# A graph network's update stage: two elementwise products take turns on two engines, and one contraction's weights in another order

## The chip, the cores and the metric

One core of one Trainium2 chip runs the whole program. The metric is device time in microseconds (us) of that core, the median of three runs. The core's engines are TensorE (PE in the profile, its weight loads PEld), VectorE (DVE), ScalarE (ACT), GpSimd (POOL) and SyncE (SP, which here issues DMAs).

## What is computed

Two message-passing layers on 6250 nodes and 206250 edges. The change is in the last stage alone, the node update of the second layer, a tensor product of every node's features `x` with its aggregated messages `a`:

```python
out0 = (jnp.einsum('eu,ev,uvw->ew', x0, y0, w000) + INV_SQRT3 * jnp.einsum('euk,evk,uvw->ew', x1, y1, w110)) / np.sqrt(fan0)
out1 = (jnp.einsum('eu,evk,uvw->ewk', x0, y1, w011) + jnp.einsum('euk,ev,uvw->ewk', x1, y0, w101)) / np.sqrt(fan1)
...
u0, u1 = _tp(x0, x1, a0, a1, wu000, wu011, wu101, wu110)
ud0, ud1 = _lin(x0, x1, lu0, lu1)
return node_features + _merge(u0 + ud0, u1 + ud1)
```

Here `x0` and `a0` have 64 scalar channels, `x1` and `a1` have 32 channels of 3 components, and everything is float32.

## The kernel before, in words

Earlier stages write the transposed node features and sums to DRAM tables X0, X1, A0, A1. `update_nodes` then walks over 14 blocks of 448 nodes (`B`); a **body** is two blocks (`hb` = 0, 1), and there are 7 bodies. A block takes 8 **steps** (`q`), 112 in all. In a step one group of four channels of `x` is treated; `s` counts the steps, `n` the 16 of a body.

For each block SP loads node-wise rows (`ND`, `NV`) and `A0`, `A1`, which hold the sums repeated over groups of four partitions (L1462 to L1466). For each step it loads into a ring of four slots of `REP` the four channels of the step, repeated over the 128 partitions in 32 groups: two rows of X0, three of X1 and three of A1 (L1472 to L1474). It issues step `s` when step `s-4` is done with its products (L1470, L1471).

The products of a step are:

- `Z0`, on VectorE (L1515): X0 rows times A0, 4 x 448 elements per partition, both operands in SBUF.
- `Z1`, on GpSimd (L1493): X1 rows times A1, 3 x 448 elements, both operands in SBUF.
- `ZC`, two instructions on VectorE (L1521): a PSUM bank times three rows of `REP`, 3 x 448 elements each. The banks `pC` and `pB` come from TensorE, which contracts w101 with a0 and w011 with x0 for this step (`inner`, L1572 and L1573). The first is multiplied by the X1 rows, the second by the A1 rows.

TensorE's `outer` (L1587, L1590) then adds the step up: 7 matmuls of `Z0` and `Z1` into `pU0`, 6 of `ZC` into `pU1` by the 0/1 matrix `fold`. Each float32 matmul stands as two records in the trace, so that 14 and 12 are counted. At a block's end come l0 and l1 (L1593, L1596), and ScalarE copies `pU0` and `pU1` out (L1548, L1549). From the second body on, TensorE also turns one tile of the body before back into node rows (`turn`, L1612, L1613) after each of its steps 1 to 7, and VectorE adds the residual (L1534).

TensorE's order in a body is written out by hand: `inner(0)`, and then for each step `inner(n+1)`, `outer(n)` and perhaps a `turn`. The first `inner` of a body therefore stands behind the last `outer` of the body before. `Z0`, `Z1`, `ZC` and the banks are doubled.

What orders the engines is semaphores. `Z0` of step s and `Z1` of step s both start when the rows are there and `used` says that `outer(s-2)` is done (L1514, L1492); nothing orders the two against each other. `outer(s)` waits for `z_ready` (the second `ZC`) and `z1_ready` (`Z1`); `inner(s+1)` for `z_ready` of step s; the first `ZC` for both banks.

Of the kernel before, what the change touches and what calls it, by code (L numbers as in the profile page):

```python
# [6 lines left out]
ALU = mybir.AluOpType  # L7
# [49 lines left out]
def wait_from(eng, sem, value):  # L57

    if not (isinstance(value, int) and value < 1):
        eng.wait_ge(sem, value)  # L60
# [1325 lines left out]
def update_nodes(nc, io, scratch, RES, out):  # L1386
# [5 lines left out]
    with ExitStack() as ctx:  # L1392
# [5 lines left out]
        l0, l1 = sb("u_l0", [S, S]), sb("u_l1", [96, V])  # L1398
        fold = sb("u_fold", [P, V])
        both = sb("u_both", [P, S])  # L1400
# [4 lines left out]
        A1 = sb("u_a1", [P, 2, 3, B])  # L1405
        REP = sb("u_rep", [P, RING, 8, B])
        Z0 = sb("u_z0", [P, 2, 4, B])
# [12 lines left out]
        rep_in = [sem(f"u_rep_in{k}") for k in range(RING)]  # L1420
        bc_done, z_ready, z1_ready, used = sem("u_bc"), sem("u_z"), sem("u_z1"), sem("u_used")
        u_done, u_ready, o_done, out_ready, out_out = sem("u_done"), sem("u_ready"), sem("u_o"), sem("u_out_ready"), sem("u_out")
# [7 lines left out]
        def _(sp):  # L1430
# [5 lines left out]
            for k in range(3):  # L1436
                sp.dma_start(l1[V * k:V * k + V, :], io["lu1"]).then_inc(w_in, 16)
            sp.dma_start(fold[:, :], io["fold"]).then_inc(w_in, 16)
            sp.dma_start(both[:, :], io["both"]).then_inc(w_in, 16)
# [17 lines left out]
            def body(i):  # L1457
                for hb in range(2):
                    block = bass.ds(2 * i + hb, 1)

                    wait_from(sp, used, QS * (2 * i + hb - 1))
                    sp.dma_start(ND[0:S, hb, :], parts_in_rows("X0", block)).then_inc(nd_in[hb], 16)  # L1462
                    sp.dma_start(ND[S:P, hb, :], parts_in_rows("A0", block)).then_inc(nd_in[hb], 16)
                    sp.dma_start(NV[:, hb, :], parts_in_rows("X1", block)).then_inc(nd_in[hb], 16)
                    sp.dma_start(flat(A0[:, hb, :, :]), quad("A0", block)).then_inc(nd_in[hb], 16)
                    sp.dma_start(flat(A1[:, hb, :, :]), quad("A1", block)).then_inc(nd_in[hb], 16)  # L1466
                    for q in range(QS):
                        s = 2 * QS * i + QS * hb + q
                        slot = (QS * hb + q) % RING
                        wait_from(sp, z_ready, s - 3)  # L1470
                        wait_from(sp, z1_ready, s - 3)  # L1471
                        sp.dma_start(flat(REP[:, slot, 6:8, :]), repeat("X0", q, block)).then_inc(rep_in[slot], 16)  # L1472
                        sp.dma_start(flat(REP[:, slot, 0:3, :]), repeat("X1", q, block)).then_inc(rep_in[slot], 16)
                        sp.dma_start(flat(REP[:, slot, 3:6, :]), repeat("A1", q, block)).then_inc(rep_in[slot], 16)  # L1474

            iterate(sp, NIT, body)

        def rep_loaded(eng, i, hb, q):
            n = QS * hb + q
            eng.wait_ge(rep_in[n % RING], 16 * 3 * (2 * QS // RING * i + n // RING + 1))  # L1480

        @blk.gpsimd
        def _(pool):
            def body(i):
                for hb in range(2):
                    for q in range(QS):
# [11 lines left out]
        def _(dve):  # L1498
# [6 lines left out]
            def body(i):  # L1505
                for hb in range(2):
                    for q in range(QS):
# [3 lines left out]
                        if q == 0:  # L1511
                            dve.wait_ge(nd_in[hb], 16 * 5 * (i + 1))
                        rep_loaded(dve, i, hb, q)
                        wait_from(dve, used, s - 1)  # L1514
                        nc.vector.tensor_tensor(  # L1515
                            Z0[:, k, :, :].rearrange("p (j v) n -> p j v n", j=2),
                            rep[:, 6:8, :].unsqueeze(2).to_broadcast([P, 2, 2, B]),
                            A0[:, hb, :, :].unsqueeze(1).to_broadcast([P, 2, 2, B]), ALU.mult)
                        dve.wait_ge(bc_done, 2 * s + 2)  # L1519
                        for m, (bank, r) in enumerate(((pC[k], 0), (pB[k], 3))):  # L1520
                            last = nc.vector.tensor_tensor(  # L1521
                                ZC[:, k, m, :, :], bank[:, :].unsqueeze(1).to_broadcast([P, 3, B]),
                                rep[:, r:r + 3, :], ALU.mult)
                        last.then_inc(z_ready, 1)
# [37 lines left out]
        def _(pe):  # L1562
# [12 lines left out]
            def outer(i, hb, q):  # L1575
# [12 lines left out]
                for m in range(2):  # L1588
                    for c in range(3):
                        last = nc.tensor.matmul(pU1[V * c:V * c + V, :], fold[:, :], ZC[:, k, m, c, :],  # L1590
                                                start=(q == 0 and m == 0), stop=False, skip_group_check=True)
# [280 lines left out]
def layout(x, src, dst, edge_attr_4, edge_attr_64, node_vec1, **w):  # L1872
# [39 lines left out]

    f["wu011"] = c(w["L1_gnn_wu011"].reshape(S, 8, 4, V).transpose(0, 1, 3, 2).reshape(S, 8 * P))

# [14 lines left out]
    f["carry_col"] = np.broadcast_to(f["carry_lane"].T, (P, P)).copy()  # L1929
    f["fold"] = (lane // 4 == np.arange(V)[None, :]).astype(np.float32)  # L1930
    f["both"] = (lane % S == np.arange(S)[None, :]).astype(np.float32)
# [20 lines left out]
```

## Time and profile before

| what | value |
|---|---|
| median of 3 runs | 6040.54 us (6028.5 to 6046.73) |
| the profiled execution, its own time | 6050.99 us |
| its span, first to last instruction | 6048.8 us |
| busy: PE / DVE / POOL / ACT | 4314.7 / 4492.4 / 3623.4 / 774.3 us |
| moved by DMA | 1220.14 MB |
| update stage, first `inner` to the end | 5268.33 to 6048.8 us |

Busy shares are averages over stages that have different limits; only the last eighth of the span is the update stage. A row of the timeline gives start, duration, engine, line, operation, output <- inputs, the number of records merged in it, and in brackets the idle time before it with what ended that. Rows that stand behind each other on one engine overlap a little, since a duration reaches to the write's end.

### The profile page before, as it was taken

To read this page: it belongs to the slowest core of one execution; us is meant where nothing else is said; L and a number is where in the kernel's file an instruction comes from. 1 tells how busy PE (TensorE), PEld (TensorE's weight loads), DVE (VectorE), ACT (ScalarE), POOL (GpSimd) and SP (SyncE) were. 2 spreads that over 40 slices of the span, in tenths; PEclk is the share of its full clock that TensorE was granted. 3 is DMA by queue.
4 is the path that set the end of the run, shared out by engine and by line. 5 is a ranking of instruction groups with operands and counts; after the bars stand their busy time and mean duration, and the time that the engine had idled before them with its cause. 6 is when DMAs were issued, how large, how long until landed. Compare 5 with 4: busy or idle time off the path is not lost. (4 is left out here: it accounts for less than half of the span.)

```text
span 6048.8 us, 108132 instructions
## 1 busy us (share of the span) xinstructions
PE 4314.7 (71%) x29270; PEld 2751.1 (45%) x29270; DVE 4492.4 (74%) x12526; ACT 774.3 (13%) x2216; POOL 3623.4 (60%) x3384
## 2 busy tenths in 40 slices
PE   7387788777878786865565555555556567699998
PEld 4144444444444445645554455554555467432322
DVE  6367767777677774568888888888888833389998
ACT  1011111111111113421111111111111100000000
POOL 0377777777777772037777777777777700164443
PEclk9999999999999996555556655656555599899999
DMA  4365565555555554355555555555555599898886
GB/s 171 104 189 181 177 189 180 188 181 179 187 178 182 187 177 146 133 164 171 172 168 170 172 172 172 173 173 172 172 172 172 157 398 421 325 321 305 290 301 230
DMA packets 517441, 1220.14 MB, mean 202 GB/s; under 512 B 111577, under 2 KB 299947, under 8 KB 491549
## 3 DMA queue, kind: packets, MB, share of 16 engines
q1 hardware_dynamic: 296164, 895.13, 44.0%
q0 software_dynamic: 158672, 282.68, 15.9%
q10 hardware_dynamic: 62514, 41.13, 2.3%
q8 instruction: 56, 0.92, 0.1%
q14 instruction: 35, 0.28, 0.0%
HBM read 841.85 MB, written 376.76 MB: 201 GB/s over the span
## 5 line engine op out<-in xcount | busy, mean ns | idle before, releaser
L1098 POOL DMA_INDIRECT m_table<-e_ms,e_rows x1616 | 1648.3, 1020 | 559.5 <-issue 541.0
L522 POOL DMA_INDIRECT e_g<-h_table,e_src x1616 | 1575.5, 975 | 497.3 <-issue 476.9
L98 DVE TENSOR_TENSOR e_pr<-e_pW,e_g 128x128 f32<-128x128 f32 (+1 forms) x4848 | 1042.7, 293 | 589.0 <-DMA e_g<-h_table,e_src 467.1
L1140 PE MATMUL e_pM<-e_yw,e_oh 128*128 128x160 f32 x3232 | 920.8, 462 | 34.3 <-issue 24.6
L1131 PE MATMUL e_pR<-e_ahead,e_below 128*128 128x100 f32 x808 | 277.1, 442 | 876.8 <-DVE e_ahead L1167 876.8
L1140 PEld LDWEIGHTS e_pM<-e_yw,e_oh 128*128 128x128 f32 x3232 | 808.1, 315 | 56.2 <-issue 48.3
L601 PE MATMUL e_pW<-e_fc,e_hid 128*128 128x448 f32 x1616 | 752.5, 593 | 0.0
L1131 PEld LDWEIGHTS e_pR<-e_ahead,e_below 128*128 128x128 f32 x808 | 184.5, 284 | 1034.1 <-DVE e_ahead L1167 729.4
L1493 POOL TENSOR_TENSOR u_z<-u_rep,u_a 128x1344 f32<-128x1344 f32 x112 | 373.2, 3333 | 407.1 <-PE u_pU L1590 283.3
L614 PE MATMUL e_pS<-e_pr,e_st 128*32 128x160 f32 x12928 | 536.0, 306 | 9.9 <-DVE e_pr L98 9.2
L614 PEld LDWEIGHTS e_pS<-e_pr,e_st 128*32 128x32 f32 x12928 | 378.4, 111 | 326.6 <-issue 241.2
L1120 ACT ACTIVATE e_ms<-e_pM 128x640 f32<-128x640 f32 x404 | 284.0, 703 | 1882.9 <-PE e_pM L1140 1882.9
L592 PE MATMUL e_pH<-e_es,e_fc 128*128 128x512 f32 x404 | 264.4, 741 | 343.1 <-DMA e_es<-in_es 339.4
L1167 DVE TENSOR_TENSOR e_ahead<-e_ahead,e_bin 128x100 f32<-128x100 f32 x1616 | 424.3, 263 | 64.5
L601 PEld LDWEIGHTS e_pW<-e_fc,e_hid 128*128 128x128 f32 x1616 | 328.1, 210 | 297.9 <-issue 282.1
L1587 PE MATMUL u_pU<-u_z,u_w 128*64 128x448 f32 x1568 | 365.5, 552 | 56.6 <-DVE u_zc L1521 53.9
L1515 DVE TENSOR_TENSOR u_z<-u_rep,u_a 128x1792 f32<-128x1792 f32 x112 | 376.3, 3360 | 37.3 <-DMA u_rep<-a_table 21.9
L1291 PE MATMUL n_pS<-n_mb,n_oh 128*64 128x160 f32 x3724 | 277.4, 309 | 109.2 <-DVE n_oh L1272 109.2
L1174 DVE SCALAR_TENSOR_TENSOR e_oh<-e_rel,e_node,e_attr 128x512 f32<-128x512 f32 x404 | 302.0, 748 | 55.5 <-DMA e_attr<-in_attr_row 54.3
L1272 DVE TENSOR_TENSOR n_oh<-n_mb,n_lanes 128x1216 f32<-128x1216 f32 x98 | 139.7, 1425 | 254.7 <-DMA n_mb<-m_table 254.7
L1291 PEld LDWEIGHTS n_pS<-n_mb,n_oh 128*64 128x64 f32 x3724 | 260.6, 141 | 124.6 <-DVE n_oh L1272 91.5
L550 ACT ACTIVATE e_w<-e_pS 128x160 f32<-128x160 f32 x404 | 122.5, 303 | 1366.9 <-DMA t_table<-e_w 1265.9
(182 smaller groups left out, 5293.2 us busy)
## 6 DMA issues: line engine op xcount, KB each, us to landing
m_table<-e_zero SPq DMA_DIRECT2D x100, 1529.5 KB
n_mb<-m_table SPq DMA_DIRECT2D x98, 1529.5 KB
e_rel<-rel_row SPq DMA_DIRECT2D x202, 512.0 KB
e_attr<-in_attr_row SPq DMA_DIRECT2D x202, 500.0 KB
u_rep<-x_table SPq DMA_DIRECT2D x112, 672.0 KB
u_rep<-a_table SPq DMA_DIRECT2D x112, 672.0 KB
e_es<-in_es SPq DMA_DIRECT2D x202, 256.0 KB
u_rep<-x_table SPq DMA_DIRECT2D x112, 448.0 KB
```

Of the source, the lines that this page charges most:

```text
L98: mult = lambda o, a, b: nc.vector.tensor_tensor(o, a, b, ALU.mult)
L522: nc.gpsimd.indirect_dma_start(G[:, 2 * k + g, t, :], None, scratch["H0"], bass.IndirectOffsetOnAxis(ap=src[:, k, tile:tile + 1], axis=0)) ...
L601: nc.tensor.matmul(pW[pair][:, :], hid[:, k, P * pair:P * pair + P], fc2[:, :], start=True, stop=True).then_inc(w_done, 1)
L614: last = nc.tensor.matmul(pS[g][WIN * c:WIN * c + WIN, :], ST[:, k, GT * g + t, c, :], taken(pr, c), start=(t == 0), stop=False, skip_grou ...
L1098: nc.gpsimd.indirect_dma_start(scratch["M"], bass.IndirectOffsetOnAxis(ap=rows[:, j, t:t + 1], axis=0), MS[:, j, t, :], None).then_inc(sen ...
L1131: nc.tensor.matmul(pR[g][:, 0, :], below[:, :], AHEAD[:, g, GT, :], start=True, stop=True)
L1140: last = nc.tensor.matmul(pM[g][:, t // 2, D * (t % 2):D * (t % 2) + D], OH[:, g, P * t:P * t + P], YW[:, k, g, :], start=True, stop=True)
L1167: nc.vector.tensor_tensor(AHEAD[:, g, t + 1, :], AHEAD[:, g, t, :], BIN[:, g, t, :], ALU.add).then_inc(ahead_ready, 1)
L1291: last = nc.tensor.matmul(pS[n % 2][HALF * b:HALF * b + HALF, :], OH[:, n % 2, b, q, :], MB[:, n % SLOTS, b, q, 0:D], start=(q == 0), stop ...
L1493: nc.gpsimd.tensor_tensor(Z1[:, n % 2, :, :], REP[:, n % RING, 0:3, :], A1[:, hb, :, :], ALU.mult).then_inc(z1_ready, 1)
L1515: nc.vector.tensor_tensor(Z0[:, k, :, :].rearrange("p (j v) n -> p j v n", j=2), rep[:, 6:8, :].unsqueeze(2).to_broadcast([P, 2, 2, B]), A ...
L1587: nc.tensor.matmul(pU0[half, :], w, z, start=(j < 2), stop=(j >= 7 * QS - 2), skip_group_check=True)
```

## The change

The 5 replicated rows: the A1 rows are no longer loaded per step. The weights wu011 are laid out so that step `q` gives in `pB`, for partition 4v + r, output channel w = 4q + r of input channel v, and not output channel w of input channel 4q + r. The second `ZC` then multiplies by `A1`, which is in SBUF for the whole block, and its fold matrix depends on `q` (8 of them, beside the old one for the first `ZC`). Per step SP issues two loads and not three.

The turns: a new semaphore `z0_ready` is raised by `Z0`; GpSimd's `Z1` of step s waits for `Z0` of step s, and VectorE's `Z0` of step s waits for `Z1` of step s-1.

```diff
-        fold = sb("u_fold", [P, V])
+        fold = sb("u_fold", [P, QS + 1, V])
...
-        REP = sb("u_rep", [P, RING, 8, B])
+        REP = sb("u_rep", [P, RING, 5, B])
...
-                        sp.dma_start(flat(REP[:, slot, 6:8, :]), repeat("X0", q, block)).then_inc(rep_in[slot], 16)
+                        sp.dma_start(flat(REP[:, slot, 3:5, :]), repeat("X0", q, block)).then_inc(rep_in[slot], 16)
                         sp.dma_start(flat(REP[:, slot, 0:3, :]), repeat("X1", q, block)).then_inc(rep_in[slot], 16)
-                        sp.dma_start(flat(REP[:, slot, 3:6, :]), repeat("A1", q, block)).then_inc(rep_in[slot], 16)
...
-            eng.wait_ge(rep_in[n % RING], 16 * 3 * (2 * QS // RING * i + n // RING + 1))
+            eng.wait_ge(rep_in[n % RING], 16 * 2 * (2 * QS // RING * i + n // RING + 1))
...
                         wait_from(pool, used, s - 1)
+                        pool.wait_ge(z0_ready, s + 1)
                         nc.gpsimd.tensor_tensor(Z1[:, n % 2, :, :], REP[:, n % RING, 0:3, :], A1[:, hb, :, :], ALU.mult).then_inc(z1_ready, 1)
...
                         wait_from(dve, used, s - 1)
+                        wait_from(dve, z1_ready, s)
                         nc.vector.tensor_tensor(
                             Z0[:, k, :, :].rearrange("p (j v) n -> p j v n", j=2),
-                            rep[:, 6:8, :].unsqueeze(2).to_broadcast([P, 2, 2, B]),
-                            A0[:, hb, :, :].unsqueeze(1).to_broadcast([P, 2, 2, B]), ALU.mult)
+                            rep[:, 3:5, :].unsqueeze(2).to_broadcast([P, 2, 2, B]),
+                            A0[:, hb, :, :].unsqueeze(1).to_broadcast([P, 2, 2, B]), ALU.mult).then_inc(z0_ready, 1)
                         dve.wait_ge(bc_done, 2 * s + 2)
-                        for m, (bank, r) in enumerate(((pC[k], 0), (pB[k], 3))):
+                        for m, (bank, by) in enumerate(((pC[k], rep[:, 0:3, :]), (pB[k], A1[:, hb, :, :]))):
                             last = nc.vector.tensor_tensor(
-                                ZC[:, k, m, :, :], bank[:, :].unsqueeze(1).to_broadcast([P, 3, B]),
-                                rep[:, r:r + 3, :], ALU.mult)
+                                ZC[:, k, m, :, :], bank[:, :].unsqueeze(1).to_broadcast([P, 3, B]), by, ALU.mult)
...
-                        last = nc.tensor.matmul(pU1[V * c:V * c + V, :], fold[:, :], ZC[:, k, m, c, :],
+                        last = nc.tensor.matmul(pU1[V * c:V * c + V, :], fold[:, q if m else QS, :], ZC[:, k, m, c, :],
...
-    f["wu011"] = c(w["L1_gnn_wu011"].reshape(S, 8, 4, V).transpose(0, 1, 3, 2).reshape(S, 8 * P))
+    f["wu011"] = c(w["L1_gnn_wu011"].reshape(S, V, 8, 4).transpose(0, 2, 1, 3).reshape(S, 8 * P))
...
-    f["fold"] = (lane // 4 == np.arange(V)[None, :]).astype(np.float32)
+    f["fold"] = np.concatenate([lane % 4 + 4 * q == np.arange(V)[None, :] for q in range(8)] + [lane // 4 == np.arange(V)[None, :]],
+                               1).astype(np.float32)
```

On VectorE the looped body before, its last two steps (`u_z` is Z0 or Z1, `u_zc` is ZC, `u_rep` and `u_a` the operands; REGISTER_ALU and ISA rows are the sequencer's own):

```order
L1515 TENSOR_TENSOR u_z<-u_rep,u_a 128x1792
L1519 ISA
L1521 TENSOR_TENSOR u_zc<-u_pC,u_rep 128x1344
L1521 TENSOR_TENSOR u_zc<-u_pB,u_rep 128x1344
L1515 TENSOR_TENSOR u_z<-u_rep,u_a 128x1792
```

The same place with the change:

```order
L60 REGISTER_ALU
L1516 TENSOR_TENSOR u_z<-u_rep,u_a 128x1792
L1520 ISA
L1522 TENSOR_TENSOR u_zc<-u_pC,u_rep 128x1344
L1522 TENSOR_TENSOR u_zc<-u_pB,u_a 128x1344
L60 REGISTER_ALU
L1516 TENSOR_TENSOR u_z<-u_rep,u_a 128x1792
```

The order of the products is unchanged; the second `ZC` reads `u_a`, and each `Z0` has one register instruction more ahead of it, for the new wait's count.

On SP, at the end of the block's loads in the first body, before:

```order
L1466 DMA u_a<-a_table 128x1x1344
L1472 DMA u_rep<-x_table 128x1x896
L1473 DMA u_rep<-x_table 128x1x1344
L1474 DMA u_rep<-a_table 128x1x1344
L1472 DMA u_rep<-x_table 128x1x896
L1473 DMA u_rep<-x_table 128x1x1344
```

And with the change:

```order
L1466 DMA u_a<-a_table 128x1x1344
L1472 DMA u_rep<-x_table 128x1x896
L1473 DMA u_rep<-x_table 128x1x1344
L1472 DMA u_rep<-x_table 128x1x896
L1473 DMA u_rep<-x_table 128x1x1344
```

One load of three per step is gone; nothing is moved past another queue. TensorE's order is the same in both.

## Rows read from the trace of the kernel before

**Rows 1.** Stretches: us, busy of PE PEld DVE ACT POOL, PE clock, DMA share, GB/s.

```profile
5284.00:5313.00 29.00, 29.00 (x155) 8.89 (x154) 24.79 (x15) 0.00 (x0) 24.50 (x5) 1.00 0.93 293
5476.00:5585.00 109.00, 100.24 (x524) 32.33 (x522) 105.14 (x55) 1.94 (x4) 48.10 (x16) 1.00 0.88 301
```

**Rows 2.** Groups by line in 5272 to 6036 us: busy, mean ns | idle before.

```profile
L1515 DVE TENSOR_TENSOR u_z<-u_rep,u_a 128x1792 f32<-128x1792 f32 x112 | 376.3, 3360 | 37.3 <-DMA u_rep<-a_table 21.9 <-PE u_pU L1590 15.1
...
L1587 PE MATMUL u_pU<-u_z,u_w 128*64 128x448 f32 x1568 | 365.5, 552 | 56.6 <-DVE u_zc L1521 53.9 <-ACT u_u L1549 1.2
```

**Rows 3.** Timeline, body 0: a step in which VectorE's product comes first.

```profile
5290.08 2.02 DVE L1515 TENSOR_TENSOR u_z<-u_rep,u_a 128x1792 f32<-128x1792 f32 x1 [0.77 <-PE u_pU L1590]
5290.12 4.90 POOL L1493 TENSOR_TENSOR u_z<-u_rep,u_a 128x1344 f32<-128x1344 f32 x1 [0.82 <-PE u_pU L1590]
...
5293.49 1.55 DVE L1521 TENSOR_TENSOR u_zc<-u_pB,u_rep 128x1344 f32<-128x1344 f32 x1
...
5295.82 2.03 DVE L1515 TENSOR_TENSOR u_z<-u_rep,u_a 128x1792 f32<-128x1792 f32 x1 [0.78 <-PE u_pU L1590]
```

**Rows 4.** Timeline, body 2: a step in which GpSimd's product comes first.

```profile
5558.71 3.04 POOL L1493 TENSOR_TENSOR u_z<-u_rep,u_a 128x1344 f32<-128x1344 f32 x1 [3.85 <-PE u_pU L1590]
...
5559.60 4.03 DVE L1515 TENSOR_TENSOR u_z<-u_rep,u_a 128x1792 f32<-128x1792 f32 x1
...
5565.02 1.54 DVE L1521 TENSOR_TENSOR u_zc<-u_pB,u_rep 128x1344 f32<-128x1344 f32 x1
...
5566.62 3.22 PE L1587 MATMUL u_pU<-u_z,u_w 128*64 128x448 f32 x14 [1.08 <-DVE u_zc L1521]
```

**Rows 5.** Timeline, TensorE: first `inner` of bodies 1 and 6, last `outer`.

```profile
5373.45 0.61 PE L1572 MATMUL u_pC<-u_nd,u_wbc 64*128 64x448 f32 x1 [0.32 <-PE u_pU L1596]
...
5924.36 0.64 PE L1572 MATMUL u_pC<-u_nd,u_wbc 64*128 64x448 f32 x1 [0.78 <-PE u_pU L1596]
...
6028.54 3.22 PE L1587 MATMUL u_pU<-u_z,u_w 128*64 128x448 f32 x14 [1.12 <-DVE u_zc L1521]
```

**Rows 6.** Timeline, TensorE: `outer(7)`, `outer(8)` of body 0, `outer(0)` of body 1.

```profile
5319.52 3.22 PE L1587 MATMUL u_pU<-u_z,u_w 128*64 128x448 f32 x14
...
5327.32 3.19 PE L1587 MATMUL u_pU<-u_z,u_w 128*64 128x448 f32 x14
...
5377.59 3.22 PE L1587 MATMUL u_pU<-u_z,u_w 128*64 128x448 f32 x14 [2.37 <-DVE u_zc L1521]
```

**Rows 7.** Timeline, TensorE, body 2: a `turn`, then `outer(7)` and `outer(8)`.

```profile
5497.74 0.43 PE L1612 MATMUL u_pO<-u_both,u_u 128*128 128x64 f32 x2
...
5498.35 0.64 PE L1572 MATMUL u_pC<-u_nd,u_wbc 64*128 64x448 f32 x1
...
5532.16 3.22 PE L1587 MATMUL u_pU<-u_z,u_w 128*64 128x448 f32 x14
...
5540.92 1.35 PE L1587 MATMUL u_pU<-u_z,u_w 128*64 128x448 f32 x6 [0.20 <-ACT u_u L1549]
```

**Rows 8.** Timeline, TensorE: `outer(15)` of body 3, `inner(0)` and `outer(0)` of body 4.

```profile
5697.16 3.22 PE L1587 MATMUL u_pU<-u_z,u_w 128*64 128x448 f32 x14 [1.12 <-DVE u_zc L1521]
...
5704.61 0.64 PE L1572 MATMUL u_pC<-u_nd,u_wbc 64*128 64x448 f32 x1 [0.82 <-PE u_pU L1596]
...
5708.85 1.35 PE L1587 MATMUL u_pU<-u_z,u_w 128*64 128x448 f32 x6 [2.47 <-DVE u_zc L1521]
```

**Rows 9.** Stretches, as rows 1: the first 14 matmuls of bodies 3 and 6.

```profile
5597.20:5602.10 4.90, 4.88 (x17) 1.43 (x18) 4.75 (x3) 0.00 (x0) 0.00 (x0) 0.65 0.73 185
...
5928.60:5933.50 4.90, 4.89 (x17) 1.52 (x20) 4.74 (x3) 0.00 (x0) 0.00 (x0) 0.65 0.72 256
```

**Rows 10.** Timeline, the stage's start: first `inner`, first `Z0`.

```profile
5268.33 1.08 PE L1572 MATMUL u_pC<-u_nd,u_wbc 64*128 64x448 f32 x1 [36.47 <-DMA u_a<-a_table]
...
5272.73 2.03 DVE L1515 TENSOR_TENSOR u_z<-u_rep,u_a 128x1792 f32<-128x1792 f32 x1 [13.88 <-DMA u_rep<-a_table]
```

**Rows 11.** DMA issues in 5200 to 6049 us: count and size.

```profile
u_rep<-a_table SPq DMA_DIRECT2D x112, 672.0 KB
```

More of the change, by code:

```diff
@@ L1420, in update_nodes @@
         rep_in = [sem(f"u_rep_in{k}") for k in range(RING)]
-        bc_done, z_ready, z1_ready, used = sem("u_bc"), sem("u_z"), sem("u_z1"), sem("u_used")
+        bc_done, z0_ready, z_ready, z1_ready, used = sem("u_bc"), sem("u_z0"), sem("u_z"), sem("u_z1"), sem("u_used")
         u_done, u_ready, o_done, out_ready, out_out = sem("u_done"), sem("u_ready"), sem("u_o"), sem("u_out_ready"), sem("u_out")
@@ L1437, in _ @@
                 sp.dma_start(l1[V * k:V * k + V, :], io["lu1"]).then_inc(w_in, 16)
-            sp.dma_start(fold[:, :], io["fold"]).then_inc(w_in, 16)
+            sp.dma_start(fold[:, :, :].rearrange("p a b -> p (a b)"), io["fold"]).then_inc(w_in, 16)
             sp.dma_start(both[:, :], io["both"]).then_inc(w_in, 16)
```

## The prediction, made before the changed kernel was run

> **What bounds the kernel now.** I read the page first, then the groups by line of the update stage, the timeline of single steps, the busy time by stretch, and last the chain of waits. Only the update stage, 5268 us to the end, is touched; the rest stays.
>
> In a step, TensorE, VectorE and GpSimd form a ring. Two modes of it stand in the trace. In body 0 `Z0` starts 0.04 us ahead of `Z1` [rows 3]: `Z0` takes 2.02 us, and `Z1` shows 4.90, that is, 2.02 of standing still and 2.88 of work. In body 2 GpSimd is ahead [rows 4]: `Z1` takes 3.04 and `Z0` 4.03, since it ends 2.02 us after the 2.88th us of `Z1` (5558.71 + 2.88 + 2.02 = 5563.61; it ends at 5563.63). So the two products exclude each other: the later one waits for the whole of the earlier, whichever it is. `ZC`, with one operand in PSUM, does not take part: in body 0 it runs in 1.55 us with `Z1` beside it, in body 2 in 1.54 [rows 3, 4].
>
> What the modes cost is seen on TensorE. In the first mode it is busy for 29.00 of 29.00 us, and a step takes 5.74 us (5290.08 to 5295.82) [rows 1, 3]. VectorE has 0.78 us to spare there and waits for TensorE. In the second mode VectorE runs without a gap, with about 2 us of this `Z0` spent on waiting, and TensorE waits 1.08 us for the `ZC` behind it [rows 4]; in body 2 it is busy for 100.24 of 109 us [rows 1]. Over the stage `Z0` has a mean of 3360 ns where it needs 2020, and `outer` waits 53.9 us for `ZC` [rows 2]. So bodies 1 to 6 are bound by VectorE, because it loses the race to GpSimd, and body 0 is bound by TensorE.
>
> **The change, part by part.**
>
> *The turns.* `Z1` now starts after `Z0` and never holds it up within a step, and `Z0` of the next step comes after `Z1`. That is the first mode by force, so all bodies should run at body 0's pace. The new ring of `Z0`, `Z1` and two handoffs takes 2.02 + 3.04 + 2h. No row shows a handoff from VectorE to GpSimd or back. From below the nearest is `ZC` to TensorE, 0.06 us (5565.02 + 1.54 to 5566.62) [rows 4]; from above I take the 0.20 us that `outer(8)` stands behind ScalarE [rows 7]. I take 0.1, since all these are releases by semaphore: 5.26 us. Even with 0.20 it is 5.46, below 5.74. Queued behind `Z0`'s new wait on VectorE are `ZC` and, in seven steps a body, the residual sum; `inner` and `outer` wait for `ZC`. VectorE's own work in a step is 2.02 + 1.55 + 1.55, at most 5.12 us, again below 5.74. Behind `Z1` nothing is queued but the next `Z1`; `outer(s)` waits for it, but stands behind `inner(s+1)`, which waits for `ZC` of the same step, done at 5.1 us, so that `Z1` at 5.2 is not late. So TensorE sets the pace.
>
> *A body at that pace*, from `inner(0)` to the next `inner(0)`:
> - From `inner(0)` to `outer(0)` 4.14 us (5373.45 to 5377.59), seven steps of 5.74 to `outer(7)`, 40.18, and from there to the next `inner(0)` 53.93 (5319.52 to 5373.45): 98.25 us [rows 3, 5, 6].
> - Six turns of 0.61 us (5497.74 to 5498.35) and the seventh, at the block's end, where `outer(7)` to `outer(8)` takes 8.76 us (5532.16 to 5540.92) and not the 7.80 of body 0 (5319.52 to 5327.32): 3.66 + 0.96 = 4.62 us [rows 6, 7].
> - In the loop TensorE's pause ahead of `inner(0)` is 0.82 us, not 0.32, and from there to `outer(0)` it is 4.24 us (5704.61 to 5708.85), not 4.14: 0.6 us [rows 5, 8].
>
> That is 103.45 us; body 1, which is written out once more before the loop, I put at 103.1. Bodies 1 to 5 took 550.91 us (5373.45 to 5924.36) [rows 5]; they would take 103.1 + 4 x 103.45 = 516.9: 34.0 us less. Body 6 took 104.18 us from its `inner(0)` to its last `outer` [rows 5] and would take 103.45 less the 7.45 from `outer(15)` to the next `inner(0)` (5697.16 to 5704.61) [rows 8], 96.0: 8.2 less. Together 42.2.
>
> From this I take back 3.4 us. Twice, in bodies 3 and 6, the first 14 matmuls of a body take 4.9 us, not 3.22, at a granted clock of 0.65: in part at 1.2 GHz and not at 2.4 [rows 6, 9]. TensorE had paused ahead of them, as at every body's start (2.47 us in body 4, [rows 8]), for `ZC`, which waits for `inner(0)`. The change leaves that pause. It passes without a loss in other bodies, so I keep the two dips: 38.8 us. The Trainium skill, page "TensorE: Matmul & The Clock Gate", section "What's actually happening", says that the clock follows how busy the array has been; with fewer pauses inside the bodies both dips would then go, and the sum would be 42.2. The rows show only the pause that stays, so the sum goes by them.
>
> *Five rows for eight.* The 112 loads of 672 KB go [rows 11], about 77 MB. Inside the bodies this is worth nothing by itself, as body 0 ran at TensorE's pace with all eight rows; but it is the cover of the first part. Body 2 moved 301 GB/s at a share of 0.88 [rows 1]. At 103.45 us the old loads would need 301 x 109/103.45 = 317 GB/s, a share of 0.93; without 16 x 0.688 MB a body, it is 211 GB/s and a share near 0.6. At the stage's start the first `Z0` comes 4.40 us after the first `inner` [rows 10], behind three loads; with two, 5/8 of the bytes, 1.65 us less. The bigger `fold`, 128 KB more, costs 0.3 at the same rate: 1.3 us gained.
>
> *The weights' order, and `ZC` reading `A1`.* TensorE has the same matmuls and weight loads, and `ZC` the same shapes: nothing. One register instruction more per step on VectorE and some on GpSimd run while the engine works or waits: nothing, and 0.1 us a step would still fit in the 0.78 to spare.
>
> **The sum**: 38.8 + 1.3 = 40.1 us. The profiled execution's 6050.99 us (span 6048.8) would be 6010.9. It lies 10.45 above the median; the median 6040.54 becomes 6000.4, 0.66% less.
>
> **The rivals.**
> - *The turns become the bound* (slower). If a handoff takes long, the ring of 5.06 + 2h sets the step. A body has 14 steps that count, 8 without a turn (5.74) and 6 with one (6.35); body 0 has 14 of 5.74. With a ring of c above 6.35 the loss over the stage is 6 x (8 (c - 5.74) + 6 (c - 6.35)) + 14 (c - 5.74); it eats up the 40.1 us at c = 6.37, h = 0.66. With h = 1.0, c is 7.06 and the loss some 107 us: 6108. For it: no row shows such a handoff, and the wait that hid GpSimd's start behind the held product is gone. Against: all releases shown are 0.06 to 0.20. The Trainium skill, page "Perfetto Trace Analysis", section "GPSIMD Engine Instruction", warns that a GpSimd span is unreliable and its spacing is to be used; a `Z1` longer than its row would act like h. Here VectorE's held product bounds it from outside at 2.88 us, so the trace speaks against that danger. Chance 0.05.
> - *Half of it.* With h = 0.5 the ring is 6.06, only steps without a turn lose, 62 x 0.32 = 20 us: 6020. For and against as above. Chance 0.10.
> - *Something else is late next.* If TensorE's 53.9 us of waiting [rows 2] merely change their releaser, to `Z1` or a load, nothing is gained: 6040. Against: body 0, where TensorE never waits, with more DMA work than the change leaves. Chance 0.05.
> - The forecast itself: 0.80.
>
> **How the numbers follow.** About 0.3% (18 us) is what a measurement of this kernel can tell from no change. The forecast and most of the half gain lie beyond it: faster 0.87. What is left of the half gain and the third rival: same 0.08. The first: slower 0.05. The forecast's own ends: with no dip left 5997, with a dip in all six bodies and nothing at the start 6008.5, and the median's own scatter of 6 to 12 us around that. With the half gain taken in, 5988 to 6020.
>
> **What would show it.** Right: `Z0` at 2.02 us in all 112, some 226 us busy; `Z1` at 3.04 and released by `Z0`; `Z0`'s idle time ended by `outer`, L1590; `inner(0)` to `inner(0)` 103 to 104 us in bodies 1 to 5; body 0 within 2 us of its 105.1; `ZC` unchanged; the stage's DMA share near 0.6; `outer`'s wait for `ZC` down to some 15 to 20 us, at the bodies' starts. Wrong: `Z0` released by `Z1` in most steps, with a step over 5.74 us, or `outer` waiting for `Z1`; or steps of 5.74 us with a total that did not fall, which would put the loss into another stage.

## The result, and the profile after

The kernel with the change takes 6021.94 us (median of 20 runs, 5998.12 to 6045.1); 20 runs of the kernel before, the three of the prediction among them, have a median of 6059.03 us (6028.5 to 6089.44). The ratio is 0.9941, 95% interval 0.9924 to 0.9958: 37.1 us less, where 40.1 were forecast. The absolute time lies 1.94 us above the top of the range, 6020, and 21.5 above the forecast 6000.4.

The two profiled executions place the gain:

| profiled execution, us | before | after | difference |
|---|---|---|---|
| start of the program to the first `inner` | 5268.33 | 5272.24 | +3.9 |
| update stage: first `inner` to the end | 780.5 | 741.8 | -38.6 |
| body 0, `inner(0)` to the next `inner(0)` | 105.12 | 103.57 | -1.55 |
| bodies 1 to 5 | 550.91 | 520.08 | -30.83 |
| body 6, to the end of the program | 124.42 | 118.16 | -6.26 |
| its own time, all in all | 6050.99 | 6015.84 | -35.15 |

The page of the kernel after, the engines' busy time and then the DMA total:

```profile
PE 4278.7 (71%) x29270; PEld 2726.9 (45%) x29270; DVE 4349.6 (72%) x12526; ACT 774.3 (13%) x2216; POOL 3597.6 (60%) x3384
...
DMA packets 501312, 1143.19 MB, mean 190 GB/s; under 512 B 109656, under 2 KB 298154, under 8 KB 475420
```

VectorE has as many instructions as before and is busy for 142.8 us less. The groups by line of the update stage say which (the line answers to [rows 2]):

```profile
L1587 PE MATMUL u_pU<-u_z,u_w 128*64 128x448 f32 x1568 | 366.9, 555 | 20.7 <-DVE u_zc L1522 14.7 <-POOL u_z L1493 4.8 <-ACT u_u L1549 1.2
L1493 POOL TENSOR_TENSOR u_z<-u_rep,u_a 128x1344 f32<-128x1344 f32 x112 | 342.1, 3054 | 403.3 <-DVE u_z L1516 403.3
L1516 DVE TENSOR_TENSOR u_z<-u_rep,u_a 128x1792 f32<-128x1792 f32 x112 | 226.8, 2025 | 127.9 <-PE u_pU L1590 94.5 <-PEq L1601 20.2 <-DMA u_rep<-x_table 11.9
L1522 DVE TENSOR_TENSOR u_zc<-u_pC,u_rep 128x1344 f32<-128x1344 f32 x112 | 173.7, 1551 | 37.1 <-PE u_pB L1573 37.1
...
L1522 DVE TENSOR_TENSOR u_zc<-u_pB,u_a 128x1344 f32<-128x1344 f32 x112 | 173.3, 1548 | 0.0
```

`Z0` fell from a mean of 3360 ns to 2025: 149.5 us of standing still that had counted as VectorE's busy time are gone. `outer`'s wait for `ZC` fell from 53.9 to 14.7 us. All of GpSimd's idle time now ends with `Z0`. Of `Z0`'s 127.9 us of idle time 94.5 end with `outer`, and 1.4, in four of the 112 steps, with `Z1`.

The timeline after, the same places as in [rows 4, 8, 10], in order of time:

```profile
5272.24 1.08 PE L1572 MATMUL u_pC<-u_nd,u_wbc 64*128 64x448 f32 x1 [35.81 <-DMA u_a<-a_table]
...
5274.99 2.02 DVE L1516 TENSOR_TENSOR u_z<-u_rep,u_a 128x1792 f32<-128x1792 f32 x1 [11.87 <-DMA u_rep<-x_table]
...
5375.81 0.61 PE L1572 MATMUL u_pC<-u_nd,u_wbc 64*128 64x448 f32 x1 [0.33 <-PE u_pU L1596]
...
5557.85 2.03 DVE L1516 TENSOR_TENSOR u_z<-u_rep,u_a 128x1792 f32<-128x1792 f32 x1 [0.78 <-PE u_pU L1590]
5558.52 3.22 PE L1587 MATMUL u_pU<-u_z,u_w 128*64 128x448 f32 x14
...
5559.96 3.05 POOL L1493 TENSOR_TENSOR u_z<-u_rep,u_a 128x1344 f32<-128x1344 f32 x1 [2.68 <-DVE u_z L1516]
...
5561.26 1.55 DVE L1522 TENSOR_TENSOR u_zc<-u_pB,u_a 128x1344 f32<-128x1344 f32 x1
...
5563.59 2.03 DVE L1516 TENSOR_TENSOR u_z<-u_rep,u_a 128x1792 f32<-128x1792 f32 x1 [0.78 <-PE u_pU L1590]
...
5691.58 4.91 PE L1587 MATMUL u_pU<-u_z,u_w 128*64 128x448 f32 x14 [2.48 <-DVE u_zc L1522]
...
5895.89 0.64 PE L1572 MATMUL u_pC<-u_nd,u_wbc 64*128 64x448 f32 x1 [0.77 <-PE u_pU L1596]
```

In the kernel before, `outer` started in the same part of body 2 at these times, and the next time at 5566.62 [rows 4]:

```profile
5553.76 3.22 PE L1587 MATMUL u_pU<-u_z,u_w 128*64 128x448 f32 x14 [1.08 <-DVE u_zc L1521]
...
5559.73 3.22 PE L1587 MATMUL u_pU<-u_z,u_w 128*64 128x448 f32 x14 [0.17 <-DVE u_zc L1521]
```

A step takes 5.74 us (5557.85 to 5563.59) in body 2, where the kernel before had needed 5.97 us from `outer` to `outer` in one step and 6.89 in the next. The handoff from `Z0` to `Z1` is 0.08 us (5557.85 + 2.03 = 5559.88, `Z1` at 5559.96), as in all steps of bodies 1 to 6; in the 16 of body 0 it is 0.15 to 0.18. `outer` no longer waits ahead of 5558.52. Most of the gain lies in steps without a `turn`: from `outer(8)` to `outer(15)` body 2 takes 39.18 us and took 44.55, from `outer(0)` to `outer(7)` 43.85 and 44.94. Bodies 1 to 5 take 104.0 us on average (5375.81 to 5895.89).

Stretches, with the columns of [rows 1]: body 2 of the kernel before as a whole; then, of the kernel after, body 2 as a whole and `outer(0)` of bodies 3, 4, 5 and 6:

```profile
5482.97:5592.98 110.01, 100.41 (x525) 32.51 (x525) 105.72 (x55) 2.32 (x6) 48.94 (x17) 1.00 0.88 301
...
5478.70:5582.20 103.50, 99.69 (x525) 32.52 (x525) 80.94 (x55) 2.26 (x6) 48.88 (x16) 1.00 0.68 214
...
5586.40:5591.40 5.00, 4.95 (x17) 1.61 (x20) 4.78 (x3) 0.00 (x0) 3.04 (x1) 0.66 0.69 219
5691.50:5696.50 5.00, 4.92 (x17) 1.52 (x20) 4.81 (x3) 0.00 (x0) 3.03 (x1) 0.66 0.70 181
5796.70:5799.90 3.20, 3.19 (x17) 1.12 (x20) 3.20 (x3) 0.00 (x0) 1.32 (x1) 1.00 0.58 178
5900.10:5905.10 5.00, 4.96 (x17) 1.64 (x20) 4.77 (x3) 0.00 (x0) 3.03 (x1) 0.66 0.63 229
```

TensorE is busy for 99.69 of 103.5 us of body 2, VectorE for 80.94 (before: 100.41 and 105.72 of 110.01). In bodies 3, 4 and 6 `outer(0)` runs at a granted clock of 0.66, in part at 1.2 GHz, as it did twice before [rows 9]; in body 5 it has 1.00 and takes 3.2 us.

### The profile page after: what moved, and what is told of

It is laid out like the page before. It is cut to its first block and busy times, and to the rows that moved or that the text cites. A ratio compares the mean times of both kernels' runs of the same rounds, so it can differ in the third digit from the quotient of the medians.

```text
span 6014.1 us, 108108 instructions
## 1 busy us (share of the span) xinstructions
PE 4278.7 (71%) x29270; PEld 2726.9 (45%) x29270; DVE 4349.6 (72%) x12526; ACT 774.3 (13%) x2216; POOL 3597.6 (60%) x3384
## 5 line engine op out<-in xcount | busy, mean ns | idle before, releaser
L1098 POOL DMA_INDIRECT m_table<-e_ms,e_rows x1616 | 1651.2, 1022 | 574.9 <-issue 555.6
L522 POOL DMA_INDIRECT e_g<-h_table,e_src x1616 | 1578.0, 976 | 497.5 <-issue 473.8
L1493 POOL TENSOR_TENSOR u_z<-u_rep,u_a 128x1344 f32<-128x1344 f32 x112 | 342.1, 3054 | 403.3 <-DVE u_z L1516 403.3
L1587 PE MATMUL u_pU<-u_z,u_w 128*64 128x448 f32 x1568 | 366.9, 555 | 20.7 <-DVE u_zc L1522 14.7
L1516 DVE TENSOR_TENSOR u_z<-u_rep,u_a 128x1792 f32<-128x1792 f32 x112 | 226.8, 2025 | 127.9 <-PE u_pU L1590 94.5
```

What stands on the lines that cost most here:

```text
L522: nc.gpsimd.indirect_dma_start(G[:, 2 * k + g, t, :], None, scratch["H0"], bass.IndirectOffsetOnAxis(ap=src[:, k, tile:tile + 1], axis=0)) ...
L1098: nc.gpsimd.indirect_dma_start(scratch["M"], bass.IndirectOffsetOnAxis(ap=rows[:, j, t:t + 1], axis=0), MS[:, j, t, :], None).then_inc(sen ...
L1587: nc.tensor.matmul(pU0[half, :], w, z, start=(j < 2), stop=(j >= 7 * QS - 2), skip_group_check=True)
```

## The experiments

The theory: VectorE had lost the race to GpSimd, and forcing `Z0` ahead of `Z1` is the gain; the three rows fewer do nothing in the bodies. The main rivals were that the lighter loads are the gain or its condition, that any fixed order would do, and that the turns themselves hold the step. "Stage" is always the time from the first `inner` to the end. All of it in one table, from the profiled execution of each kernel:

| kernel | first `inner` at | stage | bodies 1 to 5, mean | mean of `Z0`, ns |
|---|---|---|---|---|
| before | 5268.33 | 780.5 | 110.2 | 3360 |
| after | 5272.24 | 741.8 | 104.0 | 2025 |
| e1_turns_only | 5279.97 | 746.6 | 104.4 | 2025 |
| e2_rows_only | 5279.64 | 778.6 | 110.1 | 3367 |
| e3_pool_wait_only | 5282.74 | 744.8 | 104.4 | 2027 |
| e4_gpsimd_first | 5295.11 | 809.3 | 112.5 | 2025 |
| e5_dve_wait_only | 5253.37 | 788.2 | 110.5 | 3501 |
| e6_longer_z1 | 5260.30 | 777.8 | 108.2 | 2024 |
| e7_inner_ahead | 5265.71 | 722.5 | 100.8 | 2025 |
| e8_before_inner_ahead | 5273.16 | 757.8 | 106.4 | 3331 |
| e9_change_again | 5274.31 | 744.9 | 104.4 | 2024 |
| e10_inner_ahead_again | 5271.23 | 723.1 | 100.8 | 2025 |

### Each part alone: e1_turns_only and e2_rows_only

The kernel before, with the two waits and none of the rest:

```diff
+                        pool.wait_ge(z0_ready, s + 1)
                         nc.gpsimd.tensor_tensor(Z1[:, n % 2, :, :], REP[:, n % RING, 0:3, :], A1[:, hb, :, :], ALU.mult).then_inc(z1_ready, 1)
...
                         wait_from(dve, used, s - 1)
+                        wait_from(dve, z1_ready, s)
...
-                            A0[:, hb, :, :].unsqueeze(1).to_broadcast([P, 2, 2, B]), ALU.mult)
+                            A0[:, hb, :, :].unsqueeze(1).to_broadcast([P, 2, 2, B]), ALU.mult).then_inc(z0_ready, 1)
```

> The kernel before with the two new waits alone: 8 replicated rows and three loads a step, old weights' order. Order theory (the gain is that Z0 never waits for Z1's hold of the operand path; the smaller load is only cover): Z0 2.02 us in all 112, bodies 1 to 5 at 103 to 106 us, update stage from the first inner to the end 742 to 750 us (780.5 before, 741.8 with the whole change), so about 35 us less in total. Load theory (the gain comes from a third less data per step): stage 775 to 785 us, no gain. If the old loads cannot keep the faster pace, Z0 shows idle time ended by the loads and the stage lies between, 750 to 770.

The changed kernel without the two waits (five rows, the weights' order and the bigger `fold` stay):

```diff
-                        pool.wait_ge(z0_ready, s + 1)
...
-                        wait_from(dve, z1_ready, s)
...
-                            A0[:, hb, :, :].unsqueeze(1).to_broadcast([P, 2, 2, B]), ALU.mult).then_inc(z0_ready, 1)
+                            A0[:, hb, :, :].unsqueeze(1).to_broadcast([P, 2, 2, B]), ALU.mult)
```

> The changed kernel without the two waits: 5 rows, two loads a step, new weights' order. Order theory: Z0 and Z1 race as before, Z1 first in most steps of bodies 1 to 6, Z0 mean 3.2 to 3.5 us, bodies 109 to 112 us, stage 775 to 782 us, total within 5 us of before. Load theory: stage near 742 us.

Measured: the turns alone 6020.21 us (10 runs) against 6063.54 (19 runs of the kernel before), ratio 0.9944 [0.9917, 0.9972]; the rows alone 6059.08 us (10 runs), ratio 0.9997 [0.9969, 1.0024]. The turns' groups by line, and then 100 us of its body 2:

```profile
L1589 PE MATMUL u_pU<-u_z,u_w 128*64 128x448 f32 x1568 | 370.0, 559 | 22.4 <-DVE u_zc L1523 14.7 <-POOL u_z L1494 6.4 <-ACT u_u L1551 1.2
...
L1517 DVE TENSOR_TENSOR u_z<-u_rep,u_a 128x1792 f32<-128x1792 f32 x112 | 226.8, 2025 | 149.2 <-PE u_pU L1592 92.7 <-DMA u_rep<-a_table 37.4 <-PEq L1603 17.7
...
5480.00:5580.00 100.00, 96.47 (x500) 31.35 (x498) 76.72 (x54) 1.94 (x4) 45.87 (x16) 0.98 0.90 313
```

The same two views of the rows alone:

```profile
L1585 PE MATMUL u_pU<-u_z,u_w 128*64 128x448 f32 x1568 | 365.4, 552 | 54.9 <-DVE u_zc L1520 52.7 <-ACT u_u L1547 1.2
...
L1514 DVE TENSOR_TENSOR u_z<-u_rep,u_a 128x1792 f32<-128x1792 f32 x112 | 377.1, 3367 | 32.3 <-PE u_pU L1588 16.9 <-DMA u_rep<-x_table 11.9 <-PEq L1599 3.5
...
5480.00:5580.00 100.00, 91.87 (x482) 29.98 (x481) 95.11 (x51) 1.94 (x4) 43.05 (x15) 1.00 0.62 197
```

What follows: the turns carry the gain by themselves. The rows alone lower the DMA share to 0.62 and leave `outer`'s wait for `ZC` at 52.7 us. Nor are they a cover that the turns need: with eight rows the DMA engines moved 313 GB/s at a share of 0.90 and bodies 1 to 5 took 104.4 us on average, as in e9, which has five. `Z0` did wait 37.4 us for loads of A1 rows there. 14.7 of it stands ahead of the first `Z0`, and body 0 is 1.6 us longer than in e9; the rest falls into VectorE's spare time and hardly reaches TensorE, whose waits are those of the kernel after but for 1.6 us more for `Z1`.

### One wait, and the other order: e3, e4, e5

Without VectorE's wait:

```diff
                         wait_from(dve, used, s - 1)
-                        wait_from(dve, z1_ready, s)
```

> The changed kernel without VectorE's wait for Z1 of the step before; GpSimd still waits for Z0 of the same step. Order theory: the wait left out is never the last to end (Z1 ends 5.2 us after Z0's start, TensorE releases after 5.74), so Z0 stays at 2.02 to 2.1 us and the stage within 3 us of 741.8. Rival (both turns are needed): Z1 of one step still runs when Z0 of the next begins, Z0 mean over 2.2 us, stage over 750.

Measured in one run: 6029.36 us, stage 744.8. The line of `Z0`:

```profile
L1515 DVE TENSOR_TENSOR u_z<-u_rep,u_a 128x1792 f32<-128x1792 f32 x112 | 227.0, 2027 | 131.0 <-PE u_pU L1589 98.0 <-PEq L1600 20.7 <-DMA u_rep<-x_table 12.2
```

The longest `Z0` is 2.24 us, in the second step of the stage; no other is over 2.04. So the wait that was left out is not quite "never the last to end", as the expectation had it: in the kernel after it ends last in four steps, for 0.4 us at most. It is worth nothing to the stage, which is that of e9 (744.9), the changed kernel itself. GpSimd's wait alone makes the order.

Turns as well, but GpSimd first in every step:

```diff
-                        pool.wait_ge(z0_ready, s + 1)
+                        wait_from(pool, z0_ready, s)
...
-                        wait_from(dve, z1_ready, s)
+                        dve.wait_ge(z1_ready, s + 1)
```

> The changed kernel with the turns the other way round: Z0 of a step waits for Z1 of the same step, Z1 for Z0 of the step before. Order theory: this is the mode that bodies 1 to 6 had before, now in body 0 too: VectorE stands still by 1 to 2 us a step (as idle time ended by Z1, with Z0 at 2.02), bodies 109 to 113 us, body 0 about 110 to 115 with its start, stage 780 to 800 us. Rival (any fixed order removes the loss, since neither product then stands at the lock): stage near 742.

Measured in one run: 6106.25 us, stage 809.3, above the 780 to 800 that were expected for it. By line:

```profile
L1587 PE MATMUL u_pU<-u_z,u_w 128*64 128x448 f32 x1568 | 365.9, 553 | 84.2 <-DVE u_zc L1522 82.7 <-ACT u_u L1549 1.2
...
L1516 DVE TENSOR_TENSOR u_z<-u_rep,u_a 128x1792 f32<-128x1792 f32 x112 | 226.8, 2025 | 202.4 <-POOL u_z L1493 202.4
```

`Z0` has its 2025 ns here too. The time that it had spent standing still in its own row is idle time now, 202.4 us of it behind `Z1`, and `ZC` is later still: TensorE waits 82.7 us for it. So a short `Z0` is not what counts, nor that the order is fixed, but that VectorE's product comes first. That the stage came out above the forecast has a place: body 0, all in the good order before, took 121.67 us and not 105.12, 16.6 of the 29 us.

The third: GpSimd's wait taken out and VectorE's left in.

```diff
-                        pool.wait_ge(z0_ready, s + 1)
...
-                            A0[:, hb, :, :].unsqueeze(1).to_broadcast([P, 2, 2, B]), ALU.mult).then_inc(z0_ready, 1)
+                            A0[:, hb, :, :].unsqueeze(1).to_broadcast([P, 2, 2, B]), ALU.mult)
```

> The changed kernel without GpSimd's wait for Z0 of the same step; VectorE still waits for Z1 of the step before. Order theory: this wait does not set which of the two products of one step comes first, so Z1 is ahead again in most steps of bodies 1 to 6, Z0 mean 3.2 to 3.5 us, stage 775 to 782 us, as with no turns at all (778.6). Rival (either wait alone breaks the locked-in order): stage 742 to 750.

Measured in one run: 6043.4 us, stage 788.2; the line of `Z0`:

```profile
L1515 DVE TENSOR_TENSOR u_z<-u_rep,u_a 128x1792 f32<-128x1792 f32 x112 | 392.1, 3501 | 25.3 <-DMA u_rep<-x_table 11.9 <-PE u_pU L1589 9.9 <-issue 2.0
```

VectorE's wait by itself gains nothing: `Z0` shows 3501 ns, since nothing keeps the `Z1` of its own step from coming first. The stage lies above the 775 to 782 us that were expected; body 0, where GpSimd is ahead from the second block on, took 111.34 us and not 105.12, which is most of it. The total hides that in part: its first `inner` starts at 5253.37, 15 us ahead of the kernel before's, in code that is the same but for the load of `fold`, and its stage is 7.7 us longer.

### Turns that are too long: e6_longer_z1

GpSimd multiplies one row more, 448 elements, into a spare tile that nothing reads, ahead of each `Z1`:

```diff
+        SPARE = sb("u_spare", [P, B])
...
                         pool.wait_ge(z0_ready, s + 1)
+                        nc.gpsimd.tensor_tensor(SPARE[:, :], REP[:, n % RING, 0, :], A1[:, hb, 0, :], ALU.mult)
```

> The changed kernel with one more GpSimd product of 448 elements ahead of each Z1 (into a spare tile that nobody reads), which lengthens GpSimd's turn by about 1 us. Ring theory (Z0, Z1 and two handoffs of about 0.1 us bound the step once they are longer than TensorE's 5.74): ring near 6.3 us, so steps without a turn go from 5.74 to 6.1 to 6.4 us, steps with a turn stay at 6.35, VectorE waits for Z1 in most steps, stage 765 to 785 us. Rival (there is more slack in the doubled buffers than the ring says): stage 741 to 750.

Measured in one run: stage 777.8, inside the 765 to 785 that were expected; 6039.95 us in all. By line, and then the timeline of a step without a turn:

```profile
L1589 PE MATMUL u_pU<-u_z,u_w 128*64 128x448 f32 x1568 | 368.7, 558 | 51.6 <-POOL u_z L1495 35.7 <-DVE u_zc L1524 14.7 <-ACT u_u L1551 1.2
...
L1518 DVE TENSOR_TENSOR u_z<-u_rep,u_a 128x1792 f32<-128x1792 f32 x112 | 226.7, 2024 | 162.7 <-POOL u_z L1495 112.7 <-PE u_pU L1592 21.0 <-PEq L1603 16.6
...
5661.38 2.02 DVE L1518 TENSOR_TENSOR u_z<-u_rep,u_a 128x1792 f32<-128x1792 f32 x1 [1.33 <-POOL u_z L1495]
5663.48 1.14 POOL L1494 TENSOR_TENSOR u_spare<-u_rep,u_a 128x448 f32<-128x448 f32 x1 [2.14 <-DVE u_z L1518]
...
5664.58 3.04 POOL L1495 TENSOR_TENSOR u_z<-u_rep,u_a 128x1344 f32<-128x1344 f32 x1
...
5667.66 2.03 DVE L1518 TENSOR_TENSOR u_z<-u_rep,u_a 128x1792 f32<-128x1792 f32 x1 [1.32 <-POOL u_z L1495]
5667.77 3.19 PE L1589 MATMUL u_pU<-u_z,u_w 128*64 128x448 f32 x14 [0.46 <-POOL u_z L1495]
```

This is the rival "the turns become the bound", made on purpose. The step is 6.28 us (5661.38 to 5667.66), the sum of its three products and the handoffs. By the rival's formula, with c = 6.28, the loss is 6 x 8 x 0.54 + 14 x 0.54 = 33.5 us; the stage is 36.0 longer than after, and 32.9 longer than that of e9, which has as many starts of a body at the lowered clock (four) as this run. Steps with a turn stay near 6.35. The handoff back, from `Z1` to `Z0`, is 0.04 us here (5664.58 + 3.04 = 5667.62, `Z0` at 5667.66). With it the ring of the change itself is 2.02 + 0.08 + 3.05 + 0.04 = 5.19 us, so that some 0.5 us of room is left, and a GpSimd product 1.1 us longer gives nearly everything back.

### The pause that stays: e7, e8, e9, e10

The change leaves a pause of 2.5 us of TensorE at each body's start, where `inner(0)` stands behind the last `outer` and `outer(0)` waits for the `ZC` behind it. In e7 and e10 (one kernel, run twice) the `inner(0)` of the next body stands ahead of `outer(15)`, as every other `inner` does:

```diff
-            def body(i):
+            def body(i, more=True):
...
-                inner(i, *steps[0])
...
                         inner(i, *steps[n + 1])
+                    elif more:
+                        inner(i + 1, *steps[0])
                     outer(i, hb, q)
...
-            iterate(pe, NIT, body, 2)
+            inner(0, 0, 0)
+            for i in range(2):
+                body(i)
+            with pe.Fori(2, NIT - 1) as i:
+                body(i)
+            body(NIT - 1, False)
```

> The changed kernel with the first inner of a body put ahead of the last outer of the body before, so that VectorE's ZC of the new body's first step runs beside that outer. If the pause of 2.5 us at the bodies' starts is what remains: outer(15) to the next outer(0) falls from 11.1 to 11.65 us to about 8 to 8.6, inner included, TensorE's clock does not dip at the bodies' starts, stage 720 to 732 us, total 10 to 22 us below the changed kernel. Rival (ScalarE's copying out of the sums or the loop's branch holds TensorE as long): stage 738 to 745.

e8 is the same edit on the kernel before:

> The kernel before with the same move of the first inner and nothing else. Order theory: VectorE still stands at the lock, so the bodies stay bound by it and the stage stays above 755 us: the move is worth VectorE's own wait for the banks, about 4 us a body, 755 to 765. Rival (the pause at the bodies' starts is what made the order lock in, since GpSimd gets ahead there): stage 720 to 745, and the turns are not needed.

e9 is the changed kernel as it is, to stand beside e10 on one chip:

> The changed kernel once more, beside the next one. Level theory (the update stage repeats within some 5 us, and what scatters by tens of us lies in the stages ahead of it, whose code is the same): stage 740 to 747 us by dips of the clock, its start anywhere from 5250 to 5296, total 30 to 45 us below the kernel before on this chip. Rival (the gain itself differs from chip to chip): stage outside 735 to 750.

> The changed kernel with the first inner of a body ahead of the last outer of the body before, on the same chip as the changed kernel. Pause theory: stage 720 to 726 us, total 15 to 25 us below the changed kernel and 50 to 65 below the kernel before. Rival (what its first run showed was that chip's low start): total within 8 us of the changed kernel.

Measured: e7 5995.1 us (12 runs) against 6037.9 (17 runs of the kernel before on that chip), ratio 0.9926 [0.9897, 0.9955]; on another chip e9 6014.2 (11 runs) and e10 6007.77 (6 runs) against 6062.34 (16 runs), ratios 0.9924 [0.9896, 0.9953] and 0.9914 [0.9898, 0.993]. The stage, expected at 720 to 732 us, is 722.5 and 723.1, against 744.9 for e9. Of e7 by line, then `outer(15)` of a body to `outer(0)` of the next, then 101.1 us of one body:

```profile
L1587 PE MATMUL u_pU<-u_z,u_w 128*64 128x448 f32 x1568 | 362.5, 549 | 6.0 <-POOL u_z L1493 4.8 <-ACT u_u L1549 1.2
...
5666.13 3.22 PE L1587 MATMUL u_pU<-u_z,u_w 128*64 128x448 f32 x14
...
5673.42 0.64 PE L1572 MATMUL u_pC<-u_nd,u_wbc 64*128 64x448 f32 x1 [0.67 <-PE u_pU L1596]
...
5674.37 2.10 PE L1587 MATMUL u_pU<-u_z,u_w 128*64 128x448 f32 x10
...
5564.10:5665.20 101.10, 99.83 (x529) 32.40 (x526) 80.92 (x55) 1.94 (x4) 48.85 (x16) 1.00 0.70 218
```

`outer` does not wait for `ZC` at all, and from `outer(15)` to `outer(0)` it is 8.24 us (5666.13 to 5674.37), where the kernel before needed 11.69 [rows 8] and the change 11.65. Of these 3.4 us 0.96 have only moved, since the `inner` now stands between `outer(14)` and `outer(15)`; 2.45 us a body are gained. The granted clock does not fall at the start of bodies 1 to 6. With 6 x 2.45 us and 1.7 for each of three or four starts this makes 20 to 21.5 us, and the stage is 19 to 22 us shorter, in two runs of e7's kernel against two of the change. The whole time does not show it yet: e10's median is 6.4 us below e9's, where 15 to 25 were expected, e9's is 48.1 below the kernel before's, where 30 to 45 were expected, and single runs of e9 go from 5970.4 to 6054.27. e10's text gives a rival by which the totals lie within 8 us; the medians fall on its side, the stage on the other. I take the stage, since its part is repeated to within 1 us (722.5, 723.1) and the total is not.

e8's line of `Z0` tells the two gains apart:

```profile
L1515 DVE TENSOR_TENSOR u_z<-u_rep,u_a 128x1792 f32<-128x1792 f32 x112 | 373.1, 3331 | 42.7 <-DMA u_rep<-a_table 21.7 <-PE u_pU L1590 14.9 <-PEq L1601 5.9
L1587 PE MATMUL u_pU<-u_z,u_w 128*64 128x448 f32 x1568 | 362.0, 548 | 37.6 <-DVE u_zc L1521 35.2 <-ACT u_u L1549 1.2
```

The stage of e8 is 757.8 us, inside the 755 to 765 that were expected and 22.7 less than before, with `Z0` at 3331 ns as ever. So the pause is not what makes GpSimd come first. The pause and the lost race are two losses that add: 35 us lie between e8 and e7. By the stage, no kernel run here beats e7's.

## Why the prediction was right, and where it was wrong

**The mechanism was right, and its size nearly so.** In its words, "the first mode by force": all 112 `Z0` take 2.02 us, `Z1` 3.05, behind `Z0`. The stage lost 38.6 us, where the sum had 40.1. In e9, the same kernel, it is 35.6 us shorter than before, with one more start at the lowered clock and a body 0 that is only 0.15 us shorter. The terms:

| step of the prediction | forecast | measured |
|---|---|---|
| a handoff | 0.1 us | 0.08 to GpSimd (0.15 to 0.18 in body 0), 0.04 back in e6 |
| a step without a turn | 5.74 us | 5.74 |
| a body written out / in the loop, at full clock | 103.1 / 103.45 us | 102.93 / 103.46, 103.43 |
| body 6, with its slow first matmuls | 8.2 - 1.7 = 6.5 us less | 6.26 less |
| stage's start, two loads for three | 1.3 us less | 1.65 less to the first `Z0`; body 0 1.55 less (e9: 0.15) |
| `outer(0)` at a lowered clock | twice | three times: 1.7 us more (e9: four times) |
| body 2's DMA rate and share | 211 GB/s, near 0.6 | 214, 0.68 |
| `outer`'s wait for `ZC` | 15 to 20 us | 14.7 |

The first `Z0` comes 2.75 us after the first `inner` (5272.24 to 5274.99) instead of 4.40: the 1.65 us of the two loads in full, and nothing to be seen of the 0.3 us that the bigger `fold` was to cost. Bodies 3 and 4, which start at the lowered clock, took 105.13 us, outside the 103 to 104 that the prediction had named as a sign. Two slips in its working weigh next to nothing: the items of a body add up to 103.47 us, not 103.45, and the 109 us read as body 2 [rows 1] begin 7 us ahead of it; the body itself took 110.01.

**The step that failed** is the base: "the median 6040.54 becomes 6000.4", with "the median's own scatter of 6 to 12 us". 40.1 us were taken from a median of three runs that lay 18.5 us below the median of 20, 6059.03. From that base the same sum gives 6018.9, 3.0 below what was measured; as a ratio, the forecast 0.66% lies in the measured 0.42 to 0.76%. The scatter was put at 6 to 12 us, which is how far the three runs, 6028.5 to 6046.73, lie from their median; single runs of the kernel before go from 6028.5 to 6089.44, and with a base that uncertain the range, 20 us above the forecast, was too narrow.

Where such scatter sits can be read from the profiled executions, one of each run: ahead of the stage that the change touches. The first `inner` of the update stage starts between 5253.37 (e5) and 5295.11 us (e4), 41.7 us apart, in code that is the same in all twelve but for the load of `fold`, while the stage repeats to within 5 us among the four kernels that keep this order and TensorE's program (741.8, 746.6, 744.8, 744.9). Part of these 5 us is body 0 (103.57 to 106.61), part is how many bodies have the lowered clock: by the bodies' lengths three in the kernel after, four in e1, e3 and e9. Most of the start's scatter has a place. The last of 1616 gathers (L522) starts within 10 us in all twelve (2302.20 to 2312.42), the first write to `m_table` (L1098) within 32 us (2629.43 to 2661.58). In the kernel after, and then in e9, which is the same kernel:

```profile
2307.74 0.95 POOL L522 DMA_INDIRECT e_g<-h_table,e_src  x1 [0.30 <-issue]
...
2636.24 1.04 POOL L1098 DMA_INDIRECT m_table<-e_ms,e_rows  x1 [18.97 <-ACT e_ms L1121]
```

```profile
2306.51 0.95 POOL L522 DMA_INDIRECT e_g<-h_table,e_src  x1 [0.30 <-issue]
...
2657.94 1.04 POOL L1098 DMA_INDIRECT m_table<-e_ms,e_rows  x1 [18.77 <-ACT e_ms L1121]
```

The stretch between them took 328.5 us in the one and 351.4 in the other. What varies in it was not tried, and stays open. Whether the chip has a part in it is not shown either: e5 to e8 ran on one chip and start their stage at 5253 to 5273 us, e1 to e4 on another and start it at 5280 to 5295, and the kernel before has medians of 6037.9 and 6063.54 on these two; but on the chip of e9 and e10, where that median is 6062.34, the stage starts at 5274 and 5271.

**Cover that was not needed.** That "it is the cover of the first part" said of the five rows that they make room for the faster pace, from 0.93 of DMA share to 0.6. e1 ran at that pace at a share of 0.90. The sum put the rows at nothing in the bodies, and that held.

**The rivals.** The two of a long handoff fell: it is 0.08 us. e6 shows that their arithmetic was right, and that GpSimd's work is what could have brought them about. "Something else is late next" fell too: `Z1` holds TensorE for 4.8 us in the whole stage, all of it ahead of the first `outer`. In e6 the spacing of `Z0` to `Z0`, 6.28 us, is the sum of the spans and the handoffs; the warning of the Trainium skill, page "Perfetto Trace Analysis", section "GPSIMD Engine Instruction", that a GpSimd span is unreliable did no harm here.

**The clock.** The prediction kept the two dips of the clock, and there are three, in e9 four. In e7 and e8, where the pause itself is gone, none is left at the start of bodies 1 to 6, and e8 keeps the many short waits inside the bodies (35.2 us of `outer` for `ZC`, 6.1 of them ahead of the first `outer`). So the dips hang on the pause just ahead, and not on those waits. The prediction's second sum, 42.2 with both dips gone, did not come: it rested on the Trainium skill, page "TensorE: Matmul & The Clock Gate", section "What's actually happening", by which the clock follows how busy the array has been, and on fewer pauses inside the bodies. Those did become fewer, and the dips stayed.

## What to carry to other kernels

Where a VectorE product with both operands in SBUF and a GpSimd product run beside each other, look for rows of one shape with two durations: one of the two engines is standing still inside its busy time. Then let the engine with the longer chain behind it go first, by one semaphore to the other engine (e3), and price that by a stretch of the same trace that already runs in the good order. And when a whole program scatters by half a per cent, forecast the difference or the ratio, and give the absolute time a range that the scatter of its base asks for.

## What the runs showed of the hardware

- The two products exclude each other for their whole length, whichever comes second, and it doesn't show as a wait: the 88 held `Z0` of the kernel before are rows of 2.87 to 4.90 us, 3.73 on average, and a held `Z1` is one of 4.90 [rows 3]. This is what the Trainium skill, page "SBUF — State Buffer", section "Who interferes with whom", says of a VectorE instruction with two SBUF inputs beside a GpSimd one that reads SBUF, that the first to issue keeps the other out; the trace agrees, and `ZC`, with one operand in PSUM, keeps its 1.55 us beside `Z1`.
- Left to the race, GpSimd stays ahead to the body's end once it is. In the kernel before, VectorE's product comes first in the 16 steps of body 0 and in the first step of bodies 1 and 6, and in no other: in those two bodies GpSimd is ahead from the second step on. (`Z0` is short, under 2.3 us, in six more steps, 24 in all; there `Z1` was done, or nearly, when `Z0` started.) Why body 0 keeps the good order was not tried.
- DMA held a pace of 313 GB/s at a share of 0.90 in e1, with no loss in bodies 1 to 5 (104.4 us on average, as in e9).
- After the same 2.5 us pause at a body's start, TensorE's clock falls in some bodies of a run and not in others (bodies 3, 4 and 6 after; 3 and 6 before), 1.7 us each. Without the pause, in e7, e8 and e10, it falls at none of these starts.
